# Weights of the first two pieces issued from ScalarE, a first piece of two units multiplied pair by pair, and no second run of zero matmuls

## The chip, the cores and the metric

The kernel runs on one core of one Trainium2 chip. The core has TensorE (PE: matmuls, with weight loads as PEld), VectorE (DVE), ScalarE (ACT), GpSimd (POOL) and SyncE (SP); 16 DMA engines move data between HBM and SBUF, and matmuls write to PSUM. The metric is the device time of one execution in microseconds, as the median of several runs.

## What is computed

The reference is one block of a macaron network on x of 4 x 256 tokens with 256 features: a feed-forward layer with quantised weights, an attention-like layer with a gated scan along the tokens, and the same feed-forward layer again. Cut to what matters:

```python
def ffn(x):                                   # wq: int32 0..31, scale per output row
    gate = silu(qlinear(x, wq_gate, s_gate))  # qlinear(x, wq, s): x @ ((wq - 128) * s[:, None]).T
    up = qlinear(x, wq_up, s_up)              # 256 -> 704
    return qlinear(gate * up, wq_down, s_down)

def attn(x):
    i, f, g = x @ Wi.T, x @ Wf.T, x @ Wg.T
    gate = sigmoid(f)
    o = scan(gate, silu(i) * (1 - gate))      # o_t = gate_t * o_(t-1) + in_t
    out = g * rsqrt(mean(g * g) + 1e-5) * g_norm_weight * (o * sigmoid(o))
    return out @ Wo.T

x = x + 0.5 * ffn(layernorm(x))
x = x + attn(layernorm(x))
x = x + 0.5 * ffn(layernorm(x))
```

## The kernel before

The 1024 tokens are 8 tiles of 128 tokens, taken as 4 pairs of 256; two pairs form a group of 512 tokens, the widest matmul. The five engines run programs of their own, written out by hand in order, and meet on semaphores: an instruction that waits holds up all that stand behind it on its engine.

For each pair p and stage s (0, 1, 2: the three layers) VectorE takes the statistics of x (`layer_stats`, L528 to L533), GpSimd raises the variance to the power -1/2 (`layer_rstd`, L275), VectorE normalises (`normalise`, xn, L540), TensorE transposes xn in four matmuls (`transposes`, L786), ScalarE rounds the result to fp32r (`xt_high`, xt_hi, L385), and VectorE keeps the rest (`xt_low`, xt_lo, L547). A product with the weights is then two matmuls, one with xt_hi and one with xt_lo.

Gate and up weights come as 11 units of 128 columns, 128 KB each, loaded in four pieces (`PIECES`). Of each piece ScalarE sums the squares of its weights (`check_squares`, L379), GpSimd reduces the sums to one maximum (`check`, L270), and TensorE reads this as a flag (`load_flag`) and branches: small integers are exact in fp32r, and the path that is taken here uses the rounded copy w_gu (`cast`: piece 0 by VectorE L568, the others by GpSimd L255); the other path would use the full copy w_gu_32 (`full`: L573 and L260), which is written in either case.

In the first feed-forward layer the pieces come one after another (`first_group`, which calls `gate_up` for group 0, L823); after pieces 1 and 2 stand the transposes of pairs 2 and 3, which are needed for group 1. Each chunk of gate and up units is taken out of PSUM by ScalarE (`silu_gate`, L393) and VectorE (`h_product`, L560); ScalarE rounds h (`h_high`, L400) and GpSimd keeps the rest (`h_lo`, L286). Four PSUM banks hold the units in turn.

The order of the start, by engine, where the change acts:

- SyncE issues every load: the two tiles of x pair 0, x pair 1, weight pieces 0 and 1, the scales, pieces 2 and 3, x pairs 2 and 3, then the down weights, s_down and the attention weights (L210 to L228).
- TensorE multiplies zeros (`keep_warm`, L771, WARMUP times; each is two instructions in the profile), transposes pairs 0 and 1, multiplies zeros again (REWARM times), then loads the flag of piece 0.
- ScalarE loads its table, takes the squares of piece 0, xt_hi of pairs 0 and 1, the squares of pieces 1, 2 and 3, then the first silu.
- VectorE takes the statistics of pairs 0 and 1, both xn, the cast of piece 0, both xt_lo, the full copy of piece 0, the statistics of pair 2, h of chunk 0, xn of pair 2, the statistics of pair 3, h of chunk 1, xn of pair 3.
- GpSimd takes rstd of pairs 0 and 1, check 0, the casts of pieces 1 to 3, check 1, full copy 1, check 2, rstd of pair 2, full copy 2, check 3, full copy 3, rstd of pair 3, then h_lo of chunks 0 and 1.

Of the kernel before, what the change touches and what calls it, by code (L numbers as in the profile page):

```python
# [39 lines left out]
KD = D // P  # L40
# [3 lines left out]
GROUPS = ((0, 1), (2, 3))  # L44
# [3 lines left out]
HC = FULL + 1  # L48
UNITS = 2 * FULL + 1
HPARTS = 2 * FULL + 1  # L50
PIECES = (3, 3, 2, 3)
GATES = 3
ZERO_POINT = 128.0
EPS = 1e-5
# [4 lines left out]
SLOTS = 4  # L59
ADD_BY_DVE = ((0, 0), (1, 3))  # L60
LO_BY_DVE = 3
WARMUP, REWARM = 11, 4
assert 2 * TAIL == P and sum(PIECES) == UNITS and SEQ == PT


def macaron_kernel(nc, x_in, w_gu_in, w_down_in, scales_in, s_down_in, w_attn_in, out):
    with ExitStack() as ctx:
        def sb(name, shape, dt=F32):
            return ctx.enter_context(nc.sbuf_tensor(name, shape, dt))

        def sem(name):
            return ctx.enter_context(nc.semaphore(name))
# [4 lines left out]
        xt_hi = sb("xt_hi", [P, KD, TOKENS], F32R)  # L77
        xt_lo = sb("xt_lo", [P, KD, TOKENS], F32R)
# [4 lines left out]
        w_gu_raw = sb("w_gu_raw", [P, UNITS, KD, P], I32)  # L83
        w_gu = sb("w_gu", [P, UNITS, KD, P], F32R)
        w_gu_32 = sb("w_gu_32", [P, UNITS, KD, P])
# [27 lines left out]
        squares = sb("squares", [P, 2, 3 * KD * P], mybir.dt.bfloat16)  # L113
        sum_sq = sb("sum_sq", [P, len(PIECES) + 2])
        max_sq = sb("max_sq", [1, len(PIECES) + 1])

# [10 lines left out]
        x_loaded = [sem(f"x_loaded{p}") for p in range(PAIRS)]  # L127
        gu_loaded = [sem(f"gu_loaded{i}") for i in range(len(PIECES))]
        dn_loaded, scales_loaded, at_loaded = sem("dn_loaded"), sem("scales_loaded"), sem("at_loaded")
# [8 lines left out]
        xn_ready, transposed, xt_hi_ready, xt_lo_ready = sem("xn_ready"), sem("transposed"), sem("xt_hi_ready"), sem("xt_lo_ready")  # L138
        unit_done = sem("unit_done")
# [21 lines left out]
        def pair_no(s, p):  # L161

            return s * PAIRS + p

        piece_at = [sum(PIECES[:i]) for i in range(len(PIECES) + 1)]

        def pair_cols(p):
            return slice(p * PT, (p + 1) * PT)
# [4 lines left out]
        def pair_tiles(p):  # L173
            return slice(2 * p, 2 * p + 2)
# [5 lines left out]
        def bank(u):  # L180
            return ring[unit_no[u] % RING]
# [11 lines left out]
        def wait_added(eng, f, p):  # L193

            before = [(a, b) for a in range(2) for b in range(PAIRS) if (a, b) <= (f, p)]
            n = sum(k in ADD_BY_DVE for k in before)
            if (f, p) in ADD_BY_DVE:
                eng.wait_ge(added_by_dve, n)
            else:
                eng.wait_ge(added_by_pool, len(before) - n)  # L200

        block = ctx.enter_context(nc.Block())

        @block.sync
        def _(sp):
            x_tiles = x_in.rearrange("(t p) d -> p t d", p=P)
            out_tiles = out.rearrange("(t p) d -> p t d", p=P)

            def load_x(p):
                sp.dma_start(x[:, pair_tiles(p), :], x_tiles[:, pair_tiles(p), :]).then_inc(x_loaded[p], 16)  # L210

            def load_w(i):
                u = slice(piece_at[i], piece_at[i + 1])
                sp.dma_start(w_gu_raw[:, u], w_gu_in[:, u]).then_inc(gu_loaded[i], 16)

            for t in range(2):
                sp.dma_start(x[:, t, :], x_tiles[:, t, :]).then_inc(first_loaded[t], 16)
            load_x(1)
            load_w(0)
            load_w(1)  # L220
            sp.dma_start(scales[:, :], scales_in).then_inc(scales_loaded, 16)
            for i in range(2, len(PIECES)):
                load_w(i)
            load_x(2)
            load_x(3)
            sp.dma_start(w_dn_raw[:, :, :], w_down_in).then_inc(dn_loaded, 16)
            sp.dma_start(s_down[:, :], s_down_in.partition_broadcast(P)).then_inc(dn_loaded, 16)
            sp.dma_start(w_at_raw[:, :], w_attn_in).then_inc(at_loaded, 16)  # L228

            for p in range(PAIRS - 1):  # L230
                wait_added(sp, 1, p)
                sp.dma_start(out_tiles[:, pair_tiles(p), :], x[:, pair_tiles(p), :]).then_inc(stored, 16)
            for t in range(2):
                sp.wait_ge(added_by_dve, len(ADD_BY_DVE) + t)
                sp.dma_start(out_tiles[:, TILES - 2 + t, :], x[:, TILES - 2 + t, :]).then_inc(stored, 16)
            sp.wait_ge(stored, 16 * (PAIRS + 1))
# [124 lines left out]
        @block.scalar  # L361
        def _(act):

            act.wait_ge(consts_ready, 1)
            act.activation(warm[:, 1:2], warm[:, 0:1], ACT.Silu).then_inc(warmed, 1)

            def check_squares(k):

                if k < len(PIECES):
                    src = w_gu_raw[:, piece_at[k]:piece_at[k + 1]].rearrange("p u k m -> p (u k m)")  # L370
                    act.wait_ge(gu_loaded[k], 16)
                else:
                    j = k - len(PIECES)
                    src = w_dn_raw[:, HC // 2 * j:HC // 2 * (j + 1), :].rearrange("p c d -> p (c d)")
                    act.wait_ge(dn_loaded, 32)
                if k >= 2:
                    act.wait_ge(w_squared, k - 1)
                n = src.shape[1]
                act.activation(squares[:, k % 2, 0:n], src, ACT.Square, bias=neg_zero_point[:, 0:1],  # L379
                               accum_out=sum_sq[:, k:k + 1]).then_inc(w_squared, 1)  # L380

            def xt_high(s, p):

                act.wait_ge(transposed, pair_no(s, p) + 1)
                act.copy(xt_hi[:, :, pair_cols(p)], xt_ps[p % 2][:, :, :]).then_inc(xt_hi_ready, 1)  # L385
# [85 lines left out]
            act.wait_ge(consts_ready, 4)  # L471
            check_squares(0)
            xt_high(0, 0)
            xt_high(0, 1)
            for i in range(1, len(PIECES)):
                check_squares(i)
            act.wait_ge(scales_loaded, 16)
            ffn(0, {(0, 1): [(check_squares, len(PIECES))],
# [288 lines left out]
        def _(pe):  # L767

            def keep_warm(n):
                for _ in range(n):  # L770
                    pe.matmul(pair_ps[0][:, 0, 0:P], zeros[:, :], zeros[:, :], start=True, stop=True)  # L771
# [37 lines left out]
            def tokens(v, general):  # L809

                return v.bitcast(F32) if general else v

            def gate_up(f, g, ms, general):

                cols, w = group_cols(g), w_gu_32 if general else w_gu
                for part, ready in ((xt_hi, xt_hi_ready), (xt_lo, xt_lo_ready)):
                    if ms[0] == 0:
                        pe.wait_ge(ready, pair_no(2 * f, GROUPS[g][-1]) + 1)
                    for m in ms:
                        if part is xt_hi:  # L820
                            bank_free((f, g, m))
                        for k in range(KD):
                            last = pe.matmul(row(bank((f, g, m))), w[:, m, k, :], tokens(part[:, k, cols], general),  # L823
                                             start=(part is xt_hi and k == 0), stop=(part is xt_lo and k == KD - 1))
                        if part is xt_lo:
                            last.then_inc(unit_done, 1)

            def steps(first, end):

                if first == 0:  # L830
                    return [(0, 1)] + steps(2, end)
                return [(m,) for m in range(first, end)]
# [59 lines left out]
            def load_flag(i):  # L892

                pe.wait_ge(w_checked, i + 1)
                return pe.value_load(max_sq[0:1, i:i + 1].bitcast(I32), min_val=0, max_val=INF_BITS)

            def first_group(i, general):

                if general:
                    if i == 0:  # L900
                        pe.wait_ge(full_by_dve, 1)
                    else:
                        pe.wait_ge(full_by_pool, i)
                elif i == 0:
                    pe.wait_ge(cast_by_dve, 1)
                else:
                    pe.wait_ge(cast_by_pool, i)
                for ms in steps(piece_at[i], piece_at[i + 1]):
                    gate_up(0, 0, ms, general)

            def rest(general):

                for ms in steps(0, UNITS):
                    gate_up(0, 1, ms, general)
# [47 lines left out]

            transposes(0, 0)
            transposes(0, 1)
            keep_warm(REWARM)
            flag = load_flag(0)
            for i in range(len(PIECES)):

# [61 lines left out]
```

## Time and profile before

| | |
|---|---|
| median of 3 runs | 114.66 us (114.39 to 116.17) |
| span of the profiled execution, first to last instruction | 112.1 us |
| the profiled execution's own time | not listed apart from the runs; 2.3 to 2.6 us above its span by the lowest and the median |
| TensorE matmul busy | 100.0 us (89%) |
| VectorE busy | 88.0 us (78%) |
| GpSimd busy | 67.1 us (60%) |
| ScalarE busy | 61.1 us (54%) |

The profile is one execution. Times in its rows are microseconds from the start of the span. Matmuls are pipelined, so the busy time of one is longer than the distance to the next. "xN" joins N instructions of one form; the bracket at the end of a timeline row is how long the engine had been idle ahead of it and what ended the wait.

### The profile page before, as it was taken

The numbers are of one execution on the slowest core, as the hardware profiler recorded it, in microseconds if no ns is written. First come the engines' busy times: TensorE is split into PE (matmuls) and PEld (weight loads), VectorE is DVE, ScalarE is ACT, GpSimd is POOL, SyncE is SP. The second block draws the span as 40 slices with busy tenths as digits, with TensorE's granted clock in tenths as the row PEclk, the third lists the DMA queues.
The fourth block names the chain that finished last, engine by engine and source line by source line (L and its number), as shares of the span: only waits on it lengthen the run. The fifth ranks groups of instructions, "written<-read, shape, count | busy, mean of one in ns | idle before, by whom it ended". The sixth has DMA issues, their size and how long they took to land. (4 is left out here: it accounts for less than half of the span.)

```text
span 112.1 us, 1829 instructions
## 1 busy us (share of the span) xinstructions
PE 100.0 (89%) x638; PEld 89.2 (80%) x638; DVE 88.0 (78%) x172; ACT 61.1 (54%) x106; POOL 67.1 (60%) x74
## 2 busy tenths in 40 slices
PE   6969995999999959999997589989993999999990
PEld 6958783887899949999997489959763788899980
DVE  0787999799997999999998798999999555432262
ACT  5069788799965003546748264455461698771000
POOL 2277986878898346545465167521555478779540
PEclk9999999999999999999999999999999999999999
DMA  3999920000000000000000000000000000000325
GB/s 91 309 329 407 344 117 0 0 0 6 3 0 3 0 0 3 6 0 0 0 0 6 0 0 0 0 0 0 0 6 3 0 0 0 0 0 0 99 99 193
DMA packets 3372, 5.68 MB, mean 51 GB/s; under 512 B 416, under 2 KB 2592, under 8 KB 3232
## 3 DMA queue, kind: packets, MB, share of 16 engines
q1 hardware_dynamic: 3360, 5.51, 14.1%
q8 instruction: 8, 0.13, 0.5%
q14 instruction: 4, 0.03, 0.1%
HBM read 4.46 MB, written 1.05 MB: 49 GB/s over the span
## 5 line engine op out<-in xcount | busy, mean ns | idle before, releaser
L286 POOL TENSOR_TENSOR hp<-h,hp 128x512 fp32r<-128x512 f32 x20 | 26.5, 1330 | 8.8 <-ACT hp L400 8.8
L823 PE MATMUL ring<-xt_hi,w_gu 128*128 128x512 f32 x88 | 27.3, 399 | 0.1
L823 PE MATMUL ring<-xt_lo,w_gu 128*128 128x512 f32 x88 | 26.7, 392 | 0.4 <-DVE xt_lo L547 0.4
L560 DVE SCALAR_TENSOR_TENSOR h<-ring,scales,silu_g 128x512 f32<-128x512 f32 (+1 forms) x24 | 17.9, 747 | 6.4 <-ACT silu_g L393 3.6
L806 PE MATMUL pair_ps<-w_dn,hp 128*128 128x256 f32 x165 | 20.3, 283 | 0.0
L806 PEld LDWEIGHTS pair_ps<-w_dn,hp 128*128 128x128 f32 x165 | 20.1, 192 | 0.2
L823 PEld LDWEIGHTS ring<-xt_lo,w_gu 128*128 128x128 f32 x88 | 16.4, 188 | 4.3 <-DVE xt_lo L547 0.8
L393 ACT ACTIVATE silu_g<-ring,scales 128x512 f32<-128x512 f32 (+1 forms) x24 | 16.5, 686 | 5.7 <-PE ring L823 5.6
L275 POOL TENSOR_TENSOR rstd<-var_eps,neg_half 128x2 f32<-128x2 f32 x12 | 9.0, 746 | 16.6 <-DVE var_eps L533 16.5
L823 PEld LDWEIGHTS ring<-xt_hi,w_gu 128*128 128x128 f32 x88 | 15.7, 188 | 3.9 <-DVE h L560 0.4
L540 DVE TENSOR_SCALAR xn<-x,mean_var,rstd 128x256 f32<-128x256 f32 x24 | 16.8, 740 | 0.7 <-POOL rstd L275 0.4
L400 ACT CAST hp<-h 128x512 fp32r<-128x512 f32 x20 | 12.4, 618 | 4.8 <-DVE h L560 4.7
L806 PE MATMUL ring<-xt_hi,w_at_hi 128*128 128x256 f32 x48 | 13.9, 290 | 0.0
L806 PE MATMUL ring<-xt_hi,w_at_lo 128*128 128x256 f32 x48 | 13.6, 283 | 0.0
L806 PE MATMUL ring<-xt_lo,w_at_hi 128*128 128x256 f32 x48 | 13.6, 283 | 0.0
L786 PE MATMUL xt_ps<-ident,xn 128*128 128x128 f32 x48 | 7.6, 281 | 5.3 <-DVE xn L540 5.3
L385 ACT CAST xt_hi<-xt_ps 128x512 fp32r<-128x512 f32 x12 | 7.0, 584 | 8.9 <-PE xt_ps L786 8.9
L528 DVE BATCH_NORM_STATS2 stats<-x 128x6 f32<-128x256 f32 x24 | 9.0, 416 | 3.2 <-DMA x<-x_in 3.0
L786 PEld LDWEIGHTS xt_ps<-ident,xn 128*128 128x128 f32 x48 | 5.3, 142 | 7.6 <-DVE xn L540 6.6
L293 POOL TENSOR_TENSOR x<-x,delta 128x512 f32<-128x512 f32 x6 | 7.9, 1320 | 3.2 <-DVE delta L602 3.1
L547 DVE TENSOR_TENSOR xt_lo<-xt_ps,xt_hi 128x512 fp32r<-128x512 f32 x12 | 8.1, 680 | 1.7 <-ACT xt_hi L385 1.7
L602 DVE SCALAR_TENSOR_TENSOR delta<-pair_ps,s_down 128x512 f32<-128x512 f32 x7 | 4.8, 690 | 5.8 <-PE pair_ps L806 5.8
(66 smaller groups left out, 157.5 us busy)
## 6 DMA issues: line engine op xcount, KB each, us to landing
w_gu_raw<-w_gu_in SPq DMA_DIRECT2D x3, 384.0 KB, 4.2
w_at_raw<-w_attn_in SPq DMA_DIRECT2D x1, 1024.0 KB, 9.8
x<-x_in SPq DMA_DIRECT2D x3, 256.0 KB, 6.1
w_dn_raw<-w_down_in SPq DMA_DIRECT2D x1, 768.0 KB, 6.5
out<-x SPq DMA_DIRECT2D x3, 256.0 KB, 2.1
x<-x_in SPq DMA_DIRECT2D x2, 128.0 KB, 2.1
w_gu_raw<-w_gu_in SPq DMA_DIRECT2D x1, 256.0 KB, 5.3
out<-x SPq DMA_DIRECT2D x2, 128.0 KB, 1.9
```

The source lines that it names most:

```text
L275: pool.tensor_tensor(rstd[:, pair_tiles(p)], var_eps[:, pair_tiles(p)], neg_half[:, :], ALU.pow).then_inc(rstd_ready, 1)
L286: pool.tensor_tensor(lo, h32[r, n % SLOTS, :], hi.bitcast(F32), ALU.subtract).then_inc(h_lo_ready, 1)
L293: pool.tensor_tensor(x[:, pair_tiles(p), :], x[:, pair_tiles(p), :], delta[:, p % 2], ALU.add).then_inc(added_by_pool, 1)
L393: act.activation(silu_g[rows(c), n % SLOTS, :], row(bank(u))[src, :], ACT.Silu, scale=scales[src, c:c + 1]).then_inc(act_evac, 1)
L400: act.copy(hp[:, c, cols], h32[:, n % SLOTS, :]).then_inc(h_hi_ready, 1)
L528: dve.bn_stats(stats[:, t, :], x[:, t, :]).then_inc(stats_done, 1)
L540: last = dve.tensor_scalar(xn[:, t, :], x[:, t, :], mean_var[:, t, 0:1], rstd[:, t:t + 1], ALU.subtract, ALU.mult)
L547: dve.tensor_tensor(xt_lo[:, :, pair_cols(p)], xt_ps[p % 2][:, :, :], xt_hi[:, :, pair_cols(p)].bitcast(F32), ALU.subtract).then_inc(xt_lo ...
L560: dve.scalar_tensor_tensor(out=h32[r, n % SLOTS, :], in0=row(bank(u))[r, :], scalar=scales[r, HC + c:HC + c + 1], in1=silu_g[r, n % SLOTS, :],
L786: last = pe.transpose(xt_ps[p % 2][:, k, t * P:(t + 1) * P], xn[:, 2 * p + t, k * P:(k + 1) * P], ident[:, :])
L806: last = pe.matmul(ps, w, v, start=(j == 0), stop=(j == len(parts) - 1))
L823: last = pe.matmul(row(bank((f, g, m))), w[:, m, k, :], tokens(part[:, k, cols], general), start=(part is xt_hi and k == 0), stop=(part is ...
```

## The change

`PIECES` becomes (2, 3, 3, 3). ScalarE issues the loads of pieces 0 and 1 as its first two instructions, and SyncE no longer does. ScalarE takes the squares of piece 1 between xt_hi of pair 0 and xt_hi of pair 1. The units of piece 0 go through a new function, `first_units`: with xt_hi and then with xt_lo, pair 0 and then pair 1, in matmuls of 256 columns, each pair after a wait of its own. The second run of zero matmuls is gone, and the first has 12 for 11.

```diff
-PIECES = (3, 3, 2, 3)
+PIECES = (2, 3, 3, 3)
-WARMUP, REWARM = 11, 4
+WARMUP = 12
...
+        def load_w(eng, i):
+            u = slice(piece_at[i], piece_at[i + 1])
+            eng.dma_start(w_gu_raw[:, u], w_gu_in[:, u]).then_inc(gu_loaded[i], 16)
...
             load_x(1)
-            load_w(0)
-            load_w(1)
             sp.dma_start(scales[:, :], scales_in).then_inc(scales_loaded, 16)
             for i in range(2, len(PIECES)):
-                load_w(i)
+                load_w(sp, i)
...
         def _(act):
 
+            for i in range(2):
+                load_w(act, i)
             act.wait_ge(consts_ready, 1)
...
             check_squares(0)
             xt_high(0, 0)
+            check_squares(1)
             xt_high(0, 1)
-            for i in range(1, len(PIECES)):
+            for i in range(2, len(PIECES)):
                 check_squares(i)
...
+            def first_units(general):
+
+                ms, w = (0, 1), w_gu_32 if general else w_gu
+                for part, ready in ((xt_hi, xt_hi_ready), (xt_lo, xt_lo_ready)):
+                    for p in GROUPS[0]:
+                        pe.wait_ge(ready, pair_no(0, p) + 1)
+                        for m in ms:
+                            for k in range(KD):
+                                opens = part is xt_hi and p == 0 and k == 0
+                                closes = part is xt_lo and p == 1 and k == KD - 1
+                                last = pe.matmul(bank((0, 0, m))[:, p, :], w[:, m, k, :],
+                                                 tokens(part[:, k, pair_cols(p)], general), start=opens, stop=closes)
+                            if closes:
+                                last.then_inc(unit_done, 1)
...
+                if i == 0:
+                    first_units(general)
+                    return
                 for ms in steps(piece_at[i], piece_at[i + 1]):
                     gate_up(0, 0, ms, general)
...
             transposes(0, 0)
             transposes(0, 1)
-            keep_warm(REWARM)
             flag = load_flag(0)
```

## Rows read from the trace of the kernel before

**Rows 1.** The page's head.
```profile
span 112.1 us, 1829 instructions
```

**Rows 2.** Timeline of PE: start us, duration us, engine, line, operation, count, idle before.
```profile
1.04 5.06 PE L771 MATMUL pair_ps<-zeros 128*128 128x128 f32 x22 [1.04 <-DVE zeros L669]
6.69 0.63 PE L786 MATMUL xt_ps<-ident,xn 128*128 128x128 f32 x4 [0.58 <-DVE xn L540]
...
8.09 1.06 PE L771 MATMUL pair_ps<-zeros 128*128 128x128 f32 x8
9.20 1.15 PE L823 MATMUL ring<-xt_hi,w_gu 128*128 128x512 f32 x4
...
16.59 0.62 PE L823 MATMUL ring<-xt_lo,w_gu 128*128 128x512 f32 x2
18.43 0.66 PE L786 MATMUL xt_ps<-ident,xn 128*128 128x128 f32 x4 [1.21 <-DVE xn L540]
...
41.56 2.88 PE L806 MATMUL pair_ps<-w_dn,hp 128*128 128x256 f32 x22
```

**Rows 3.** Timeline of DVE, the first 19 us.
```profile
4.73 0.75 DVE L528 BATCH_NORM_STATS2 stats<-x 128x6 f32<-128x256 f32 x2 [0.61 <-DMA x<-x_in]
...
6.81 0.74 DVE L540 TENSOR_SCALAR xn<-x,mean_var,rstd 128x256 f32<-128x256 f32 x2 [0.26 <-POOL rstd L275]
...
9.52 0.55 DVE L573 TENSOR_SCALAR w_gu<-w_gu_raw 128x768 f32<-128x768 int32 x1
10.59 0.75 DVE L528 BATCH_NORM_STATS2 stats<-x 128x6 f32<-128x256 f32 x2 [0.52 <-DMA x<-x_in]
...
12.12 0.75 DVE L560 SCALAR_TENSOR_TENSOR h<-ring,scales,silu_g 128x512 f32<-128x512 f32 x1 [0.19 <-ACT silu_g L393]
12.78 1.03 DVE L540 TENSOR_SCALAR xn<-x,mean_var,rstd 128x256 f32<-128x256 f32 x2
...
15.72 2.65 DVE L540 TENSOR_SCALAR xn<-x,mean_var,rstd 128x256 f32<-128x256 f32 x2 [0.17 <-POOL rstd L275]
```

**Rows 4.** Timeline of ACT, from its first squares to its first silu.
```profile
5.86 0.94 ACT L379 ACTIVATE squares<-w_gu_raw,neg_zero_point 128x768 bf16<-128x768 int32 x1 [3.64 <-DMA w_gu_raw<-w_gu_in]
...
7.36 0.59 ACT L385 CAST xt_hi<-xt_ps 128x512 fp32r<-128x512 f32 x1 [0.47 <-PE xt_ps L786]
8.29 0.59 ACT L385 CAST xt_hi<-xt_ps 128x512 fp32r<-128x512 f32 x1 [0.35 <-PE xt_ps L786]
8.77 0.94 ACT L379 ACTIVATE squares<-w_gu_raw,neg_zero_point 128x768 bf16<-128x768 int32 x1
...
11.33 0.67 ACT L393 ACTIVATE silu_g<-ring,scales 128x512 f32<-128x512 f32 x1
```

**Rows 5.** Timeline of POOL: the full copy of piece 2, and two h_lo.
```profile
12.73 0.61 POOL L260 TENSOR_SCALAR w_gu<-w_gu_raw 128x512 f32<-128x512 int32 x1
...
15.65 2.57 POOL L286 TENSOR_TENSOR hp<-h,hp 128x512 fp32r<-128x512 f32 x2
```

**Rows 6.** Windows: stretch, length, busy PE PEld DVE ACT POOL, granted clock, DMA share, GB/s.
```profile
2.00:4.00 2.00, 2.00 (x12) 2.00 (x11) 1.07 (x5) 0.21 (x2) 0.00 (x0) 1.00 0.89 244
4.00:6.00 2.00, 2.00 (x10) 1.81 (x9) 1.35 (x7) 0.14 (x1) 0.73 (x2) 1.00 1.04 376
...
17.00:18.00 1.00, 0.22 (x1) 0.00 (x0) 1.00 (x2) 1.00 (x4) 1.00 (x1) 1.00 0.00 0
...
111.50:112.10 0.60, 0.00 (x0) 0.00 (x0) 0.00 (x0) 0.00 (x0) 0.00 (x0) 0.78 0.00 0
```

**Rows 7.** Timeline of SyncE's DMA issues, the first five.
```profile
0.73 0.86 SPq L217 DMA_DIRECT2D x<-x_in  x2
1.64 0.43 SPq L210 DMA_DIRECT2D x<-x_in  x1
2.11 0.94 SPq L214 DMA_DIRECT2D w_gu_raw<-w_gu_in  x2
```

**Rows 8.** DMA issues from 1.0 to 2.1: count, KB each, us to landing.
```profile
x<-x_in SPq DMA_DIRECT2D x1, 256.0 KB, 3.1
```

More of the change, by code:

```diff
@@ L210, in load_x @@
                 sp.dma_start(x[:, pair_tiles(p), :], x_tiles[:, pair_tiles(p), :]).then_inc(x_loaded[p], 16)
-            def load_w(i):
-                u = slice(piece_at[i], piece_at[i + 1])
-                sp.dma_start(w_gu_raw[:, u], w_gu_in[:, u]).then_inc(gu_loaded[i], 16)
             for t in range(2):
```

## Prediction

> **What bounds the kernel now.** I read the page first for the span [rows 1], then the timeline of each engine over the first 20 us, because every line of the diff acts there, and last the stretches of DMA and clock. The question is which engine sets the time at the end of the start stage, since only that is passed on to the rest.
>
> On TensorE the reader is to see one gap [rows 2]. The last products of pieces 0 to 2 are issued from 16.59 and end at 17.21; then TensorE stands idle 1.21 us, until the transposes of token pair 3 at 18.43, which waited for VectorE's xn. From 18.43 the gate and up products follow one another. So nothing that TensorE does before 17.2 sets the end by itself: until then it has 1.21 us to spare, and it is VectorE's second pair of xn, 15.72 to 18.37 [rows 3], that starts the rest.
>
> VectorE's row of work is followed back from there. The two xn of pair 3 took 2.65 us where two at 6.81 took 0.74 [rows 3]: beside them GpSimd ran two h_lo subtractions of 2.57 us in all, from 15.65 [rows 5]. Before them stand h of chunk 1, the statistics of pair 3 and, at 12.78, the xn of pair 2 (1.03 us, beside GpSimd's full-precision copy of piece 2, 0.61 us from 12.73). Before that VectorE has two short waits: 0.19 us at 12.12 for ScalarE's first silu, and 0.52 us at 10.59 for the load of x pair 2. Both engines thus arrive nearly together: ScalarE begins that silu at 11.33 and is busy without a break from 8.29 to there, with xt_hi of pair 1 and the squares of pieces 1, 2 and 3 [rows 4]. Whatever moves either of them by more than some 0.2 us moves the end.
>
> **The change part by part.** *Weights from ScalarE's queue.* Pieces 0 and 1 leave SyncE's queue, where they were issued behind x (x of pair 0 at 0.73, pair 1 at 1.64, the weights from 2.11) [rows 7]. They are now 2 and 3 units of 128 KB each, 640 KB, issued from ScalarE at about 0.73 and 1.2, so beside the first x tiles and ahead of pair 1. ScalarE pays two issues of about 0.47 us (SyncE's two took 0.94 us) ahead of its table load; its row shows 3.64 us idle up to 5.86 [rows 4], which hides that, and would still hide it if piece 0 landed 2 us sooner. SyncE's later loads are issued 0.94 us sooner, but their bytes still stand behind the same bytes, so I count no gain for x pair 2.
>
> What is late is x pair 1. It landed 3.1 us after 1.64 [rows 8], at 4.74, and VectorE was waiting for it (0.61 us, statistics at 4.73) [rows 3]. The 524 kB of x and the 655 kB of the two pieces now share the same stretch. The queues moved 244 GB/s between 2 and 4 us and 376 GB/s between 4 and 6 [rows 6]. No trace here shows two queues at once, so I bound the delay. Below: x is served first, landing unchanged, 0. Above: all weights pass ahead of it at the old pace; 488 kB by 4.0 us and the other 691 kB at 376 GB/s take 1.84 us, so it lands at 5.84, 1.1 us late. Between: all 1,179 kB at 376 GB/s from 2.0 us land after 3.14 us, at 5.14, 0.4 us late. I take 0.4: the row from 2 to 4 shows a DMA share of 0.89 at the lower rate, with small x packets alone in it, so there is room for weights to fill, but not for all of them.
>
> On this the Trainium skill, "DMA: Bandwidth & Descriptors", section "Issuing engines are not separate DMA queues", says that DMAs started by different engines run on the same 16 DMA engines and interleave, and that a second issuing engine saves only issue time. By that rule x pair 1 would be late by the middle bound; the rate in the rows is the only part of it that this trace shows.
>
> *ScalarE's new order.* The squares of piece 1, with their wait for its load, now stand between xt_hi of pair 0 and of pair 1; behind them queue that second xt_hi and, for it, VectorE's xt_lo and TensorE's products of pair 1. The load itself is in by about 5.9 even at the upper bound, so the wait costs nothing and the squares do. Start to start, xt_hi costs 0.48 us (8.29 to 8.77) and the squares of 3 units 0.94 [rows 4]. Before, xt_hi of pair 1 began at 8.29. Now it is 7.36 + 0.48 + 0.94 = 8.78, and 9.18 with x late by 0.4. After it stand the squares of pieces 2 and 3, now 3 units each (piece 2 had 2 units; the three squares from 8.77 to 11.33 take 2.56, so it took 0.68). The first silu begins at 9.18 + 0.48 + 0.94 + 0.94 = 11.54, where it was 11.33: 0.21 us later. What is removed, 0.35 us of idle before 8.29, is used up by piece 2's larger square and the late x.
>
> *VectorE.* xt_lo of pair 1 follows xt_hi, so it moves by 0.89 (9.18 for 8.29), and the full copy of piece 0 behind it from 9.52 to 10.41. That copy shrinks from 3 units to 2, 0.55 to 0.37 us. The statistics of pair 2 start at 10.78 for 10.59: 0.2 us later, the same amount as by ScalarE's way. The wait for x pair 2 is gone under it.
>
> *GpSimd.* Piece 2 has 3 units, so its cast and its full copy cost half as much again: the copy, 0.61 us for 2 units [rows 5], comes to about 0.9. It lies beside the xn of pair 2, which cost 0.29 us more than two free ones (1.03 for 0.74) [rows 3]; I add 0.2 us there (bounds 0 and 0.3). The longer cast stands ahead of copies that are not on the path.
>
> *TensorE.* One zero matmul more in the first run is two instructions, 0.46 us at 0.23 each; the run ends at 6.56 for 6.10, in the 0.58 us of idle ahead of the first transposes at 6.69 [rows 2]. The second run, 8 instructions and 1.06 us from 8.09, goes. The first products could then start at about 8.4 for 9.20, an estimate: where the second run stood, and some 0.3 us for the flag and the branch (xt_hi of pair 0 ends at 7.95). They are 16 of 256 columns in place of 8 of 512. A row of 22 of 256 columns lasted 2.88 us; less the 0.28 of one, that is 0.12 us from start to start, 1.92 us for the 16. With x late by 0.4, the high half of pair 1 waits for xt_hi until 9.77, and the three quarters behind it take 1.44 us: unit 1 is done about 11.2 and unit 0 a little sooner, ahead of the silu at 11.54. So this gain lies under ScalarE and VectorE, and under the 1.21 us gap; it is worth nothing here.
>
> **Sum.** 0.2 us from x and ScalarE's order, 0.2 us from GpSimd's longer copy: +0.4 us on a span of 112.1 us, 112.5. The times are longer than the span (114.66 the median, 114.39 the lowest), 2.3 to 2.6 us that the change doesn't touch; on the median that gives 115.1 us. The bounds: with x on time, ScalarE's silu comes 0.2 sooner, which VectorE's 0.19 us of waiting takes up, against 0 to 0.3 from the copy: 114.5 to 114.8. With x late by 1.1: +0.9 and +0.3, 115.9.
>
> **Rivals.** *The start carries through (faster).* TensorE's earlier products let what follows run earlier, so that the gap at 18.43 is only as late as the products: at most 9.20 - 8.4 = 0.8 us, 113.9. It decides if the first silu waits for TensorE and not for ScalarE's squares. Against it stand ScalarE, busy from 8.29 to the silu, and the 1.21 us gap itself; for it, that VectorE did wait 0.19 us on that silu.
>
> *The second h_lo comes too late to block (faster).* Two xn took 2.65 us because each met one h_lo. If chunk 1's rounded h is not there when the first h_lo ends, some 1.3 us after it starts, the second xn runs free at 0.37 us and 0.95 us go: 113.7. For it, everything before is re-timed by some tenths; against it, h_lo starts with the very rstd that the xn waits for, and both of its inputs move with VectorE.
>
> *It is hidden (no change).* x pair 1 lands on time or nearly: 114.7. For it speaks that x is issued at the same instant as before; against it, that ScalarE's weights are then in the same stretch.
>
> *The clock falls (slower).* The first zero matmuls took 5.06 us for 22, 0.23 each, the second run 1.06 us for 8, 0.13 each: the same instruction at two paces, as at 1.2 and 2.4 GHz, though the column prints 1.00 for both stretches. At the end of the span, from 111.5 to 112.1, with no matmul left, the granted clock is 0.78, so part of it lies at the lower level; in the stretch from 17 to 18 with 0.22 us of matmuls it stayed at 1.00 [rows 6]. Without the second run TensorE has only transposes between about 6.6 and 8.4. If it fell, 16 products at 0.24 would add 1.9 us, of which about 0.3 us of slack before the silu is free: +1.6, and so 116.7. The idle stretch is nearer to the one of 17 to 18 than to the end.
>
> **Chances.** Forecast: 0.52. Hidden: 0.20. The start carries through: 0.09; the late h_lo: 0.08. Clock: 0.11. The range takes in the forecast, the hidden case and the first faster one, whose 113.9 is its best, and leaves out most of the late h_lo and of the clock: 113.8 to 116.2 for some 8 in 10. The likeliest case alone is 114.8 to 115.9. A difference under 2% (2.3 us) is about what a measurement of this kernel cannot tell from none. Faster by more than 2% needs under 112.4, more than both gains together: 0.03. Slower by more than 2% needs over 117.0, the clock and a late x together: 0.05. Within 2%: 0.92.
>
> **What would show it.** Right: statistics of pair 1 near 5.1, the squares of piece 1 between the two xt_hi, the first silu near 11.5, xn of pair 2 at 1.2 us, and TensorE's wait for xn ending near 18.8. x pair 1 on time with the wait ending at 18.4 shows the hidden case; a wait that ends by 17.6 the faster one; products of 256 columns 0.24 us apart the clock. I am wrong above all if x pair 1 is late by more than 1.1 us, or if the two xn of pair 3 no longer last 2.65 us.

## The result, and the profile after

The changed kernel is slower: 122.79 us as the median of 4 runs (121.92 to 123.51) against 115.41 us (114.39 to 117.37), a ratio of 1.077 [1.070, 1.083]. Some executions of a kernel come out 1.5% or more slower than its others; ratios here leave such runs out, and so are not those of the medians. The forecast was 115.1 us, with a chance of 0.05 on slower by more than 2%. The head of the page of after, its busy times and the granted clock over the span in 40 slices:

```profile
span 121.6 us, 1833 instructions
...
PE 102.5 (84%) x640; PEld 91.7 (75%) x640; DVE 90.6 (74%) x172; ACT 61.2 (50%) x106; POOL 66.8 (55%) x74
...
PEclk9975559999999999999999999999997699999997
```

The span grew by 9.5 us [rows 1] while TensorE's matmuls are only 2.5 us busier than before, so most of the loss is waiting. The clock, once at 1.00 nearly throughout, has two dips: at the start, and at about three quarters of the span.

The timeline of VectorE of after shows where the first one begins (columns as in rows 3):

```profile
4.49 0.43 DVE L529 BATCH_NORM_STATS2 stats<-x 128x6 f32<-128x256 f32 x1 [3.50 <-DMA x<-x_in]
5.39 0.43 DVE L529 BATCH_NORM_STATS2 stats<-x 128x6 f32<-128x256 f32 x1 [0.48 <-DMA x<-x_in]
...
6.69 0.75 DVE L529 BATCH_NORM_STATS2 stats<-x 128x6 f32<-128x256 f32 x2 [0.45 <-DMA x<-x_in]
...
8.76 3.89 DVE L541 TENSOR_SCALAR xn<-x,mean_var,rstd 128x256 f32<-128x256 f32 x2 [0.26 <-POOL rstd L273]
...
18.73 0.99 DVE L541 TENSOR_SCALAR xn<-x,mean_var,rstd 128x256 f32<-128x256 f32 x2
...
21.64 2.67 DVE L541 TENSOR_SCALAR xn<-x,mean_var,rstd 128x256 f32<-128x256 f32 x2 [0.17 <-POOL rstd L273]
```

Two things differ from [rows 3]. The statistics of pair 1 start at 6.69 for 4.73: x is 1.96 us late. Then the two xn of pair 1 last 3.89 us for 0.74. What lies beside them is in the timeline of GpSimd of after:

```profile
8.70 0.30 POOL L268 CROSS_LANE_REDUCE max_sq<-sum_sq 128x1 f32<-128x1 f32 x1
8.98 2.41 POOL L253 TENSOR_SCALAR w_gu<-w_gu_raw 128x768 fp32r<-128x768 int32 x3
11.37 0.35 POOL L268 CROSS_LANE_REDUCE max_sq<-sum_sq 128x1 f32<-128x1 f32 x1
11.69 0.82 POOL L258 TENSOR_SCALAR w_gu<-w_gu_raw 128x768 f32<-128x768 int32 x1
```

The casts of pieces 1 to 3 run back to back, since all three pieces are in by then. Taken apart (the groups of instructions of after between 9.0 and 9.5, then between 12.0 and 12.6), the first xn lasts through all three casts, and the second through the full copy:

```profile
L541 DVE TENSOR_SCALAR xn<-x,mean_var,rstd 128x256 f32<-128x256 f32 x1 | 2.8, 2784 | 0.3 <-POOL rstd L273 0.3
...
L541 DVE TENSOR_SCALAR xn<-x,mean_var,rstd 128x256 f32<-128x256 f32 x1 | 1.2, 1186 | 0.0
```

The timeline of TensorE of after shows what that does to its start (columns as in rows 2):

```profile
1.04 4.37 PE L772 MATMUL pair_ps<-zeros 128*128 128x128 f32 x24 [1.04 <-DVE zeros L670]
8.65 1.08 PE L787 MATMUL xt_ps<-ident,xn 128*128 128x128 f32 x4 [3.23 <-DVE xn L541]
12.71 1.11 PE L787 MATMUL xt_ps<-ident,xn 128*128 128x128 f32 x4 [2.98 <-DVE xn L541]
13.84 2.04 PE L839 MATMUL ring<-xt_hi,w_gu 128*128 128x256 f32 x8
15.69 1.91 PE L839 MATMUL ring<-xt_lo,w_gu 128*128 128x256 f32 x8
...
24.36 0.66 PE L787 MATMUL xt_ps<-ident,xn 128*128 128x128 f32 x4 [0.70 <-DVE xn L541]
```

TensorE stands idle for 3.23 and 2.98 us, its transposes take 1.1 us for 0.63, and its 16 products of 256 columns come about 0.24 us apart. The windows of after (columns as in rows 6) put the granted clock at 0.50, the lower of its two levels (1.2 GHz), and show a second fall behind a wait in the third layer:

```profile
8.00:10.00 2.00, 1.08 (x4) 0.71 (x4) 1.74 (x3) 0.23 (x1) 2.00 (x4) 0.50 1.09 401
...
14.00:16.00 2.00, 2.00 (x10) 2.00 (x11) 1.52 (x4) 2.00 (x4) 0.31 (x1) 0.50 0.26 111
...
18.00:20.00 2.00, 2.00 (x10) 1.63 (x9) 1.94 (x5) 1.31 (x3) 1.26 (x3) 1.00 0.04 8
...
90.00:92.00 2.00, 0.22 (x2) 0.22 (x3) 2.00 (x3) 0.50 (x1) 1.58 (x2) 1.00 0.02 4
92.00:94.00 2.00, 2.00 (x10) 1.62 (x9) 0.98 (x2) 0.98 (x2) 0.28 (x1) 0.70 0.00 0
94.00:96.00 2.00, 2.00 (x6) 1.59 (x5) 1.35 (x2) 0.66 (x2) 1.00 (x1) 0.50 0.00 0
```

Step by step along the path, in microseconds of the two timelines:

| | before | after | later by |
|---|---|---|---|
| statistics of pair 1 start | 4.73 | 6.69 | 1.96 |
| xn of pair 1 end (6.81 + 0.74; 8.76 + 3.89) | 7.55 | 12.65 | 5.10 |
| first silu starts | 11.33 | 17.27 | 5.94 |
| transposes of pair 3 start | 18.43 | 24.36 | 5.93 |
| transposes after the wait in the third layer | 85.86 | 91.78 | 5.92 |
| last addition of VectorE ends | 110.00 | 117.31 | 7.31 |
| span | 112.1 | 121.6 | 9.5 |

So 5.9 us are lost before 24.4 us and carried through two layers unchanged; 1.4 come with the second fall of the clock; and 2.2 come behind the last addition, mostly in SyncE's wait for the last store. That wait, in the waits of SyncE of before and then of after:

```profile
SPq L67 <- DMA out<-x: 1.4, 1, 1.4
```
```profile
SPq L67 <- DMA out<-x: 3.6, 1, 3.6
```

Neither of the last two items is shown to be the change's. For the wait, the profiles below have either value, 1.4 in four and 3.4 to 3.7 in eight, with and without parts of the change. As for the second fall, the time from the transposes of pair 3 to the last addition is 91.6 us in before and in four of the profiles below, and 93.0 in after and in four others, those in which the clock falls in the third layer. Among the four at 91.6 are three with x late and xn held as in after; among those at 93.0 is one with x on time. So what the experiments explain is the 5.9 us. The profiles are compared by the start of the transposes of pair 3 and by the end of the last addition, and whole times by the ratio. In a profile beside which nothing else is said, columns are as above.

### The profile page after: what moved, and what is told of

Its sections match the earlier page's. It is cut to its first block and busy times, and to the rows that moved or that the text cites. A ratio compares the mean times of both kernels' runs of the same rounds, so it can differ in the third digit from the quotient of the medians.

```text
span 121.6 us, 1833 instructions
## 1 busy us (share of the span) xinstructions
PE 102.5 (84%) x640; PEld 91.7 (75%) x640; DVE 90.6 (74%) x172; ACT 61.2 (50%) x106; POOL 66.8 (55%) x74
## 5 line engine op out<-in xcount | busy, mean ns | idle before, releaser
L541 DVE TENSOR_SCALAR xn<-x,mean_var,rstd 128x256 f32<-128x256 f32 x24 | 19.9, 871 | 0.7 <-POOL rstd L273 0.4
L787 PE MATMUL xt_ps<-ident,xn 128*128 128x128 f32 x48 | 8.5, 305 | 10.2 <-DVE xn L541 10.1
L787 PEld LDWEIGHTS xt_ps<-ident,xn 128*128 128x128 f32 x48 | 5.9, 155 | 12.5 <-DVE xn L541 9.0
L807 PEld LDWEIGHTS ring<-xt_hi,w_at_hi 128*128 128x128 f32 x48 | 9.2, 192 | 0.0
```

Source lines behind the costliest of these rows:

```text
L541: last = dve.tensor_scalar(xn[:, t, :], x[:, t, :], mean_var[:, t, 0:1], rstd[:, t:t + 1], ALU.subtract, ALU.mult)
L787: last = pe.transpose(xt_ps[p % 2][:, k, t * P:(t + 1) * P], xn[:, 2 * p + t, k * P:(k + 1) * P], ident[:, :])
L807: last = pe.matmul(ps, w, v, start=(j == 0), stop=(j == len(parts) - 1))
```

## The experiments

**Theory A** (my reading of the traces): loads on a second queue share the DMA engines with x and delay x pair 1; pieces 0 to 3 are then all there when xn of pair 1 runs, GpSimd's casts stand back to back, and they hold VectorE; TensorE idles twice and its clock falls. The rivals put the loss into the rest of the change: the split first piece with its new order, or the missing second run of zeros. The letters in the expectations are these theories, as each text says.

### The loads back on SyncE, the rest of the change kept

```diff
             load_x(1)
+            load_w(sp, 0)
+            load_w(sp, 1)
...
-            for i in range(2):
-                load_w(act, i)
             act.wait_ge(consts_ready, 1)
```

> The changed kernel with one part undone: pieces 0 and 1 are issued by SyncE behind x pair 1 again. Theory A (the late x pair 1 starts it: xn of pair 1 then meets GpSimd's casts and is held 3.15 us, and the clock falls in the idle time): the statistics of pair 1 are back near 4.73, the two xn of pair 1 near 0.74 us, the wait of TensorE for xn of pair 3 ends at 18.0 to 18.9, the time is 114.3 to 115.6. Theory B (the missing second run of zero matmuls lowers the clock and that alone is the loss): products of 256 columns still 0.24 us apart, time 118 or more. Theory C (the pairwise products and the new cut cost it): 118 or more at full clock.

Measured: 116.34 us, ratio 1.015 [1.005, 1.026]. Nearly the whole loss is gone. The timelines of VectorE, then of TensorE, of this kernel:

```profile
4.75 0.75 DVE L529 BATCH_NORM_STATS2 stats<-x 128x6 f32<-128x256 f32 x2 [0.60 <-DMA x<-x_in]
...
6.82 0.74 DVE L541 TENSOR_SCALAR xn<-x,mean_var,rstd 128x256 f32<-128x256 f32 x2 [0.26 <-POOL rstd L275]
...
12.91 1.24 DVE L541 TENSOR_SCALAR xn<-x,mean_var,rstd 128x256 f32<-128x256 f32 x2
```
```profile
8.73 1.42 PE L839 MATMUL ring<-xt_hi,w_gu 128*128 128x256 f32 x8 [0.46 <-DVE w_gu L569]
...
12.01 0.72 PE L824 MATMUL ring<-xt_hi,w_gu 128*128 128x512 f32 x2 [0.91 <-POOL max_sq L270]
...
18.78 0.66 PE L787 MATMUL xt_ps<-ident,xn 128*128 128x128 f32 x4 [0.56 <-DVE xn L541]
```

x is on time, xn of pair 1 is free, the products run at the full clock, and the transposes of pair 3 are 0.35 us later than before, the last addition 0.33 (110.33). The rest of the change costs tenths of a microsecond up to there; that the time is still above the 114.3 to 115.6 that I expected goes, in this profile, with a wait of 3.7 us for the last store, where before had 1.4. xn of pair 2 takes the 1.2 us that the forecast gave it. GpSimd's casts wait for their pieces here, each by itself:

```profile
7.33 0.92 POOL L255 TENSOR_SCALAR w_gu<-w_gu_raw 128x768 fp32r<-128x768 int32 x1 [0.26 <-DMA w_gu_raw<-w_gu_in]
8.87 0.83 POOL L255 TENSOR_SCALAR w_gu<-w_gu_raw 128x768 fp32r<-128x768 int32 x1 [0.63 <-DMA w_gu_raw<-w_gu_in]
9.90 0.84 POOL L255 TENSOR_SCALAR w_gu<-w_gu_raw 128x768 fp32r<-128x768 int32 x1 [0.20 <-DMA w_gu_raw<-w_gu_in]
```

### Before, with its two first loads issued from ScalarE and nothing else

```diff
             load_x(1)
-            load_w(0)
-            load_w(1)
...
+            for i in range(2):
+                u = slice(piece_at[i], piece_at[i + 1])
+                act.dma_start(w_gu_raw[:, u], w_gu_in[:, u]).then_inc(gu_loaded[i], 16)
             act.wait_ge(consts_ready, 1)
```

> The kernel before with one part of the change alone: ScalarE issues pieces 0 and 1 (3 units each, 768 KB), all else as before, second run of zero matmuls too. Theory A: x pair 1 is later than in the changed kernel, 2.0 to 2.5 us; at least one xn of pair 1 lasts over 1.5 us beside GpSimd's casts; time 118 to 122. Theory B and theory C: no part of their cause is in it, 114.3 to 115.5.

Measured: 122.39 us, ratio 1.071 [1.056, 1.086]: the loads alone do it. Here they are 786 kB (6 units), and x pair 1 is later still. The timeline of VectorE:

```profile
7.14 0.75 DVE L529 BATCH_NORM_STATS2 stats<-x 128x6 f32<-128x256 f32 x2 [0.82 <-DMA x<-x_in]
...
9.22 2.89 DVE L541 TENSOR_SCALAR xn<-x,mean_var,rstd 128x256 f32<-128x256 f32 x2 [0.27 <-POOL rstd L273]
```

The clock stood at 0.50 from 8 to 18 us, the transposes of pair 3 started at 24.59, and the last addition ended at 117.57.

### Before, without the second run of zeros

```diff
-WARMUP, REWARM = 11, 4
+WARMUP = 12
...
             transposes(0, 1)
-            keep_warm(REWARM)
```

> The kernel before without the second run of zero matmuls and with 12 in the first. Theory A: x pair 1 on time, first silu within 0.3 us of 11.33 unless the clock falls, at most 1.0 us slower: 114.3 to 115.7. Theory B: granted clock at half level from the first products, silu later by 2 us or more, 117 or more. Theory C: 114.3 to 115.5.

Measured: 115.73 us, ratio 1.011 [1.002, 1.019]. The granted clock stays at 1.00 through the start, the first products begin at 9.09 and the transposes of pair 3 at 18.68. Taking the zeros away by itself does not make the clock fall in the start; in the changed kernel it fell behind the idle stretches of 3 us. In the third layer of this profile it did fall to 0.50, with x on time, and the last addition ends at 111.64.

### One piece on ScalarE's queue in place of two; and the same loads issued later

```diff
             load_x(1)
+            load_w(sp, 1)
...
-            for i in range(2):
-                load_w(act, i)
+            load_w(act, 0)
             act.wait_ge(consts_ready, 1)
```

> The changed kernel, in which ScalarE issues piece 0 alone (256 KB) and SyncE issues piece 1 behind x pair 1. Theory A, with the amount now measured: x was 1.95 us late beside 655 kB and 2.41 beside 786 kB, so about 3.0 us for each MB of weights issued beside it; 262 kB make 0.8 us: statistics of pair 1 at 5.4 to 5.7; GpSimd's casts still meet its xn, at least one of them over 0.6 us. Rival D (a second queue in use is enough): x pair 1 still later than 6.3.

Measured: 120.77 us (116.67 to 121.96). The statistics of pair 1 start at 5.46, 0.73 us late, but VectorE did not wait for x there: it was busy with pair 0, whose tiles it had awaited until 4.16. The landing itself is the better measure. x pair 1 took 3.7 us from its issue, for 3.1 [rows 8]:

```profile
x<-x_in SPq DMA_DIRECT2D x1, 256.0 KB, 3.7
```

So it is 0.6 us late for 262 kB of weights. In the changed kernel, with 655 kB, it took 5.0 us, and with the 786 kB of the loads alone 5.5: 1.9 and 2.4 us late. These two are well above the scatter (2.7 to 3.5 us in the profiles with all these loads on SyncE), the first hardly. They make some 3 us per MB of weights, a little more than these bytes take by themselves (376 GB/s [rows 6] is 2.7 us per MB), and rival D falls, since the delay goes with the bytes. Even with x so little late, xn of pair 1 is held in full:

```profile
7.53 3.90 DVE L541 TENSOR_SCALAR xn<-x,mean_var,rstd 128x256 f32<-128x256 f32 x2 [0.26 <-POOL rstd L274]
```

The second kernel puts ScalarE's loads behind its warm activation:

```diff
-            for i in range(2):
-                load_w(act, i)
             act.wait_ge(consts_ready, 1)
             act.activation(warm[:, 1:2], warm[:, 0:1], ACT.Silu).then_inc(warmed, 1)
+            for i in range(2):
+                load_w(act, i)
```

> The changed kernel, in which ScalarE issues its two loads behind the table load and the first activation, so at about 2.2 us in place of 0.72; the queue is the same. Theory A (x is late because the weights move beside it): x pair 1 lands at 4.7 to 5.3 in place of 6.64, its xn take under 1.6 us, transposes of pair 3 at 18.4 to 19.6, time 114.5 to 117. Rival D (a second queue slows the first whenever both are in use): x pair 1 still after 6, 120 or more.

Measured: 121.13 us, ratio 1.047 [1.030, 1.063]. What I expected of A missed: the trace has the two issues at 1.55, while the table was loading, not behind it at 2.2 as I had reckoned. They then met x pair 1 (issued at 1.64) and not pair 0, which was on time. Pair 1's statistics start at 6.10, 1.37 us late. xn of pair 1 is held for 3.89 us and the transposes of pair 3 start at 23.77. So the delay is not one of the first tiles, or of issuing: bytes issued at the same time as x share the time with it. The stretch from 2.0 to 4.5 us of the changed kernel shows how; its DMA queues (packets, MB, share of the 16 engines' time), and then that of the kernel before:

```profile
q10 hardware_dynamic: 220, 0.50, 59.6%
q1 hardware_dynamic: 253, 0.23, 27.9%
```
```profile
q1 hardware_dynamic: 591, 0.67, 91.1%
```

The two queues move nearly the same number of packets, but ScalarE's (q10) have twice the bytes, so x, in q1, gets a third of the bytes. The Trainium skill, "DMA: Bandwidth & Descriptors", section "Queues, rings and completion order", says that a DMA engine goes round the queues that have work, packet by packet; these rows, 220 packets against 253, agree.

### The casts kept behind xn of pair 1

In the changed kernel, one wait on GpSimd:

```diff
             check(0)
+            pool.wait_ge(xn_ready, 2)
             for i in range(1, len(PIECES)):
                 cast(i)
```

> The changed kernel, in which GpSimd waits for xn of pair 1 before its first cast; nothing else. Theory A: x pair 1 still lands 1.95 us late, but the two xn of pair 1 take about 0.75 us in place of 3.89; the transposes of pair 1 start near 9.6 in place of 12.71; 2.5 to 3.2 us are gained on the changed kernel, 119 to 120.3. Theories B and C: nothing gained, 122 to 123.

Measured: 119.38 us, ratio 1.035 [1.023, 1.047]. The timeline of VectorE:

```profile
8.64 0.73 DVE L542 TENSOR_SCALAR xn<-x,mean_var,rstd 128x256 f32<-128x256 f32 x2 [0.27 <-POOL rstd L273]
```

The hold is gone (0.73 for 3.89), and the transposes of pair 3 start at 21.13, 3.23 us sooner than in the changed kernel. x is nearly as late as there (6.57 for 6.69) and the clock still falls in the start.

### Zeros where TensorE stood idle

The changed kernel with 24 for 12 zero matmuls ahead of the transposes and 12 more between the two pairs' transposes; no wait is taken away.

```diff
-WARMUP = 12
+WARMUP = 24
...
             transposes(0, 0)
+            keep_warm(12)
             transposes(0, 1)
```

> The changed kernel with zero matmuls in TensorE's two idle stretches: 24 in the first run for 12, and 12 between the transposes of pairs 0 and 1. Theory A with the clock as its third link: the granted clock stays at 1.00 to the first products, these are 0.12 us apart, the first silu waits for ScalarE and not for TensorE and starts 0.8 to 1.2 us sooner than 17.27; the transposes of pair 3 start at 23.3 to 23.7 for 24.36; 0.7 to 1.1 us gained on the changed kernel. Theory B (the clock is the whole loss): the transposes of pair 3 are back near 18.5. Theory A without the clock: 24.4, nothing gained.

Measured: 118.84 us (117.68 to 120.21). The page's line of the clock and the timeline of TensorE:

```profile
PEclk9999999999999999999999999999999999999999
```
```profile
13.71 1.19 PE L839 MATMUL ring<-xt_hi,w_gu 128*128 128x256 f32 x8 [0.47 <-issue]
...
22.69 0.66 PE L787 MATMUL xt_ps<-ident,xn 128*128 128x128 f32 x4 [0.58 <-DVE xn L541]
```

x is late (6.55) and xn of pair 1 held (3.89) as before, yet the transposes of pair 3 are 1.67 us sooner and the last addition 3.07 us (114.24). x came 0.14 us sooner here, so the clock cost some 1.5 us in the start, more than I had expected; the other 1.4 are the second fall, which didn't come in this profile, nor in the two above with one piece on ScalarE's queue or the loads issued later.

### Both together: does the sum close?

The kernel with the casts behind xn, and 24 zero matmuls at the start:

```diff
-WARMUP = 12
+WARMUP = 24
```

> The changed kernel with two of its three losses taken away: GpSimd's casts wait for xn of pair 1, and the first run has 24 zero matmuls. Theory A: only the late x is left, 1.8 to 2.0 us; xn 0.75 us, products 0.12 us apart, transposes of pair 3 at 19.9 to 20.6 for 18.43 in the kernel before. If more than these three is lost: later than 20.8.

Measured: 116.86 us, ratio 1.023 [1.011, 1.036]. Clock 1.00 in the start, xn of pair 1 0.73, and the transposes of pair 3 at 20.20, as expected: 1.77 us later than before, with x pair 1 late by 1.98 (6.71). With hold and low clock taken away, what is left of the start's loss is x's own lateness. The two remedies together gave 4.16 us there, where singly they gave 3.23 and 1.67, so the two losses overlap by some 0.7. (A fall of the clock from 87.6 to 91.0 remains in its third layer.)

### h_lo kept behind xn, in the kernel before

The same remedy for the 2.65 us of [rows 3], and for its like in the third layer:

```diff
             layer_rstd(0, 3)
+            pool.wait_ge(xn_ready, 4)
             h_lo(0, 0, 0)
...
             layer_rstd(2, 2)
+            pool.wait_ge(xn_ready, 11)
             h_lo(1, 0, 0)
             layer_rstd(2, 3)
+            pool.wait_ge(xn_ready, 12)
```

> The kernel before, in which GpSimd waits for xn of pair 3 of the first layer, and of pairs 2 and 3 of the third, ahead of the h_lo that ran beside them. If GpSimd's work holds VectorE's xn wherever they meet: the two xn of 2.65 us in the first layer and of 2.62 us in the third take 0.75 us each, TensorE's waits of 1.21 and 2.00 us for them fall to 0 to 0.3, 2 to 3 us gained on the kernel before, 111.5 to 113. If the xn are slow for another reason: nothing gained, or 0.5 to 1.5 us lost to later h_lo.

Measured: 109.76 us, ratio 0.956 [0.948, 0.965]: faster than both kernels, the best version here, and by more than I had expected. The profiled execution took 114.07 us, but shows the effect in VectorE's timeline:

```profile
7.21 1.35 DVE L543 TENSOR_SCALAR xn<-x,mean_var,rstd 128x256 f32<-128x256 f32 x2 [0.26 <-POOL rstd L275]
...
17.47 0.74 DVE L543 TENSOR_SCALAR xn<-x,mean_var,rstd 128x256 f32<-128x256 f32 x2 [0.17 <-POOL rstd L275]
```

xn of pair 3 is free, TensorE no longer waits for xn there (1.21 us [rows 2]) or at the place of its 2.00 us in the third layer, and the last addition ends at 108.07 for 110.00 in spite of a late x.

This profile also shows the changed kernel's loss on a small scale, with all loads on SyncE. x pair 1 happened to come 0.4 us late (statistics at 5.13), and the second xn of pair 1 met the cast of piece 1: 1018 ns for 413 of the first, with GpSimd's next cast still waiting 0.67 us for its piece. The granted clock fell to 0.50 between 9 and 11 us, behind waits of TensorE of 1.56 and 0.89 us, and the first silu started at 13.05 for 11.33.

With the wait ahead of the casts as well:

```diff
             check(0)
+            pool.wait_ge(xn_ready, 2)
             for i in range(1, len(PIECES)):
```

> The kernel before with the h_lo waits, and GpSimd's casts too behind xn of pair 1. Where x pair 1 lands on time its casts did not meet xn, so the same time as with the h_lo waits alone, 109.5 to 110.5, but with fewer slow runs; if the casts matter at other places, up to 0.5 us either way.

Measured: 110.76 us, ratio 0.964 [0.951, 0.977], no better than without. In the profile x is early (statistics of pair 1 at 4.39), both waits of TensorE for xn are gone as well, and the last addition ends at 105.74.

### x pair 1 on ScalarE's queue, the weights left on SyncE's

The kernel with h_lo behind xn, and:

```diff
-            load_x(1)
             load_w(0)
...
+            x_pair = x_in.rearrange("(t p) d -> p t d", p=P)[:, pair_tiles(1), :]
+            act.dma_start(x[:, pair_tiles(1), :], x_pair).then_inc(x_loaded[1], 16)
             act.wait_ge(consts_ready, 1)
```

> The kernel of the h_lo waits, and besides x pair 1 issued by ScalarE as its first instruction in place of SyncE's third; the weights stay on SyncE. Theory A: the second queue carries what the start waits for, its 256 KB are issued 0.9 us sooner and share the stretch with 256 KB of x pair 0 and, later, weights: statistics of pair 1 at 4.2 to 4.9 for 4.73; within 0.5 us of the kernel of the h_lo waits. Rival D: x pair 0 and 1 both a microsecond or more later, 1 us or more lost.

Measured: 112.09 us. The profiled run took 110.09, close to the 109.76 of the kernel that it starts from, and the three others 112.03 to 113.20, so no gain shows, and whether there is a loss stays open. In the profile x pair 1 lands at 3.7 (0.72 + 3.0), but pair 0's second tile, which shares the time, is read only at 4.07, and the statistics of pair 1 start at 4.83: the second queue again exchanged one transfer's time for another's. Rival D's microsecond did not come.

### The rest of the change with all the waits

The loads on SyncE, the change otherwise whole, casts and h_lo behind xn:

```diff
             check(0)
+            pool.wait_ge(xn_ready, 2)
...
             layer_rstd(0, 3)
+            pool.wait_ge(xn_ready, 4)
...
             layer_rstd(2, 2)
+            pool.wait_ge(xn_ready, 11)
             h_lo(1, 0, 0)
             layer_rstd(2, 3)
+            pool.wait_ge(xn_ready, 12)
```

> The new cut, the pairwise products, ScalarE's new order and no second run of zero matmuls, the loads on SyncE's queue, and GpSimd's casts and h_lo behind xn. With TensorE's wait for xn of pair 3 gone, an earlier start can carry through: 0 to 0.8 us faster than the kernel before with the same waits. If ScalarE's squares still set the first silu: within 0.3 us of it.

Measured: 113.31 us, ratio 0.994 [0.983, 1.005], where the kernels with the same waits and the old first piece have 0.956 and 0.964. I had expected a little gain from the early products, or the same time as those. The timeline of TensorE:

```profile
9.09 1.42 PE L843 MATMUL ring<-xt_hi,w_gu 128*128 128x256 f32 x8 [0.47 <-issue]
10.34 1.11 PE L843 MATMUL ring<-xt_lo,w_gu 128*128 128x256 f32 x8
12.56 0.72 PE L828 MATMUL ring<-xt_hi,w_gu 128*128 128x512 f32 x2 [1.11 <-POOL max_sq L270]
```

A first piece of two units is used up at 11.45, and the flag of piece 1 stands behind GpSimd's three casts: TensorE waits 1.11 us for it, and the second silu 1.66 for TensorE. In this profile the last addition ends at 107.50, 1.76 us later than with the same waits and the old first piece (105.74); x came 0.70 us later in it (5.09 for 4.39), so about 1.1 us is left for the new cut, the size of that wait. The rest of the difference of 3 to 4% was not taken apart.

## Why the prediction was wrong

**x pair 1 late by 0.4 us, at most 1.1: the step that failed first.** Measured are 1.96 us for 655 kB. The upper bound was no bound: it let x land as soon as all bytes of x and weights had been moved. By the same reckoning x alone, 524 kB, would have landed at 4.10 in the kernel before (488 kB by 4.0 us, the rest at 376 GB/s), but it landed at 4.74. The windows from the start of the span to 4.74 in before, and to 5.84 in after, have:

```profile
0.00:4.74 4.74, 3.70 (x17) 3.70 (x18) 1.37 (x7) 1.49 (x2) 1.30 (x11) 1.00 0.56 166
```
```profile
0.00:5.84 5.84, 4.37 (x24) 4.18 (x24) 1.04 (x4) 2.30 (x4) 0.84 (x10) 1.00 0.67 212
```

At 166 GB/s some 790 kB had been moved when x pair 1 landed in before, far more than x; at 212 GB/s some 1,240 kB had been moved by 5.84 in after, more than x and both pieces, as the bound had it, and still x came only at 6.6. So the pace was right, and what failed was to set a landing reckoned from bytes against a measured one: the 0.64 us between 4.10 and 4.74 dropped out. Had the weights been put down at their own time behind the measured landing, 655 kB at 376 GB/s, it would have been 1.74 us. The forecast had named this as what would make it wrong above all.

**xn of pair 1: the step that was left out.** The forecast moved VectorE by the lateness of x and gave xn its old 0.74 us. It had read the very effect in [rows 3, 5], and even added 0.2 us of it at pair 2, yet never laid the casts beside a later xn of pair 1. In the run with the loads back on SyncE the casts wait for their pieces by 0.26, 0.63 and 0.20 us; with the weights early and x late, all three stand together just where xn falls. Tenths of a microsecond decide it. The first cast began 0.56 and 0.51 us behind the start of xn of pair 1 in before and in that run, and neither xn was held; 0.37 in the kernel of the h_lo waits, and the second was; 0.22 in after, and both were. That is the largest term: 3.15 us, and 3.23 us sooner without it. Since x late by 0.6 us was enough for the whole of it, and by 0.4, with the weights where they were, for a part, the forecast would have missed it even with its own figure for x.

**The clock: a rival with the right price and the wrong trigger.** It had 0.11, at +1.6 us, for want of the second zeros. Without these alone the clock stays at 1.00 in the start; it fell to 0.50 behind waits of 3.23 and 2.98 us, which the forecast didn't foresee because x and xn were priced too low. Its price held: some 1.5 us in the start. The forecast took it as an independent event, where here it came with TensorE's waits for a late x and a held xn.

**What held.** With the loads undone, most of the other steps come out as put down: xn of pair 2 1.24 us, no gain from the earlier products, since VectorE's xn still ends TensorE's wait. The first silu came at 11.10, where the forecast's sum without its 0.4 us for x is 11.14. That wait ended at 18.78; the forecast's 18.8 had 0.2 us of a late x in it and would be 18.6 without, so that the two figures agree is partly luck. So the small terms, on which most of the working was spent, were right to some tenths, and the one edit that was costed in a paragraph carried the whole result. "The start carries through" fell (with the first products at 8.73, 0.47 us sooner than before, the transposes of pair 3 were no sooner), "hidden" fell, and the late h_lo didn't occur (2.67 us in after).

**The sum's frame.** The forecast had 2.3 to 2.6 us between span and time, from a span and times of different executions. Runs that give both show 1.7 to 2.2, and 1.9 in the profiled one (123.51 for 121.6). That is some 0.5 us, not what decided.

## What to carry to other kernels

Don't put bulk loads on a second queue beside the transfer that the start waits for: price its delay as about the full time of the bytes put beside it, on top of the landing that was measured (here 1.9 us for 655 kB and 2.4 for 786). When a load gets earlier or later, go through all work that it releases and ask whether GpSimd's part of it now lies beside a VectorE instruction that the path waits for; a wait that keeps GpSimd's bulk work behind VectorE's short critical instruction was worth 4% in the kernel before. And price an idle TensorE with the clock that it has afterwards, not with the idle time alone.

## What the runs showed of the hardware that was not expected

- One waiting xn can be passed by a whole row of GpSimd instructions: 2784 ns, through three casts, where one alone takes 0.4 us. I had taken one GpSimd instruction per xn from the two h_lo of [rows 3, 5]. The Trainium skill, "SBUF — State Buffer", section "Who interferes with whom", has VectorE and GpSimd share a pair of ports under an exclusive lock; the rows agree, and add that the row goes on when GpSimd's next instruction stands ready. Where that waited 0.67 us for its piece, in the kernel of the h_lo waits, xn was held by one cast only.
- The same wait of 2.0 us for xn in the third layer was followed by a clock of 1.00 in five profiles, before among them, and by a fall to 0.50 in five others, after among them. The start does not decide it: the fall came once with x on time, and stayed away twice with x late, xn held and the clock low in the start. What does was not tried.
- The wait for the last store is 1.4 us in some profiles and 3.4 to 3.7 in others. In the longer ones a transfer of the instruction queue (16 KB, 1.3 us in after) starts ahead of the last packets of the store, and these come behind it. That is only seen; its cause was not tried.
- ScalarE's DMA issues ran during its table load, 0.65 us sooner than their place in the program had me think.
